# Two-layer gated cross-attention kernel: both halves of layer 0 keys begun together, FFN clips moved, final tiles resized

## The edit

- The first halves of the first slabs of both key halves are loaded, split and multiplied with context slice 0, then the rest with slice 1 (step `KF`). Then the slabs of the two halves alternate. x is loaded after six slabs instead of four, and turned after one more slab. More of the second half's products come after the first half's norms begin.
- `WARM` is 5, not 12.
- `WP` 5 and 6 stand ahead of `LN` 1, and no longer wait for xn; the last slab's clip on VectorE is placed earlier.
- The final column tiles are 512, 384 and 128 wide instead of 384, 384 and 256.
- `HIGHS_AT` and `LOWS_AT` are new lists (left out here).

```diff
--- before.py
+++ after.py
@@ -24,7 +24,7 @@
 KVLEN = CTX + QLEN
 KVPAD = KVLEN + 1
 CPAD = CTX + 1
-WARM = 12
+WARM = 5
 G = 4
 GQ = G * QLEN
 BANK = 512
@@ -37,7 +37,7 @@
 EX, RANK = 8, 16
 NW = EX + EX * RANK
 LIMIT = 448.0
-UP_COLS = (slice(0, 384), slice(384, 768), slice(768, HID))
+UP_COLS = (slice(0, 512), slice(512, 896), slice(896, HID))
 UPS = len(UP_COLS)
 SMALL = 2 + 4 + EX
 FACTOR = float(EX) * (32.0 / 16.0)
@@ -194,36 +194,46 @@
             put("XH", n, q)
 
     L0, L1 = LAYERS
-    put("FIRST", 0)
-    put("CH", 0)
-    put("CH", 1)
+    for m in range(2):
+        put("FIRST", m)
+        put("CH", m)
     for i in range(1, PAIRS):
         put("CH", 2 * i)
         put("CH", 2 * i + 1)
     put("LN", 0)
     put("XN", 0)
-    for c in range(CHUNKS):
-        for j in range(PAIRS):
-            multiply(("wk0", c, j), "KV", "k", c, j)
-            if (c, j) == (0, PAIRS - 1):
-                turn_x(0)
-            if (c, j) == (1, 0):
-                for i in range(PAIRS):
-                    multiply(("wk0", 0, i), "KX", 0, i)
-                put("KN", 0, CT)
-                put("KS", 0, CT)
-                multiply(("wk0", 1, 0), "KX", 1, 0)
-            if c == 1:
-                if j in (1, 2):
-                    for t in (2 * j - 2, 2 * j - 1):
-                        put("KT", 0, t)
-                        put("KH", 0, t)
-        tiles = KVT if c else CT
-        for t in range(tiles):
+    def normed_keys(c, tiles):
+        for t in tiles:
             put("KN", c, t)
             if t:
                 put("KS", c, t - 1)
-        put("KS", c, tiles - 1)
+        if tiles[-1] == (KVT if c else CT) - 1:
+            put("KS", c, tiles[-1])
+
+    def turned_keys(c, tiles):
+        for t in tiles:
+            put("KT", c, t)
+            put("KH", c, t)
+
+    for m in range(2):
+        multiply(("wk0", m, 0), "KF", m)
+    multiply(("wk0", 0, 1), "KV", "k", 0, 1)
+    multiply(("wk0", 1, 1), "KV", "k", 1, 1)
+    multiply(("wk0", 0, 2), "KV", "k", 0, 2)
+    turn_x(0)
+    multiply(("wk0", 0, 3), "KV", "k", 0, 3)
+    normed_keys(0, range(CT))
+    for i in range(PAIRS):
+        multiply(("wk0", 0, i), "KX", 0, i)
+    put("KN", 0, CT)
+    put("KS", 0, CT)
+    for i in range(2):
+        multiply(("wk0", 1, i), "KX", 1, i)
+    turned_keys(0, range(2))
+    multiply(("wk0", 1, 2), "KV", "k", 1, 2)
+    turned_keys(0, range(2, KVT))
+    multiply(("wk0", 1, 3), "KV", "k", 1, 3)
+    normed_keys(1, range(KVT))
     for j in range(PAIRS):
         multiply(("wv0", 0, j), "KV", "v", 0, j)
         tops(j)
@@ -257,10 +267,10 @@
     for h in range(2):
         output(L0, L0.groups - 1, h)
     final_output(L0, range(2, G))
+    put("WP", 5)
+    put("WP", 6)
     put("LN", 1)
     put("XN", 1)
-    for k in range(5, KS - 1):
-        put("WP", k)
     for j in range(PAIRS):
         if j == PAIRS - 1:
             turn_x(1)
...
 CLIPS_AT = (
-    412,
+    399,
 )
...
@@ -354,7 +364,7 @@
     return queue + [(kind, n) for _, n, kind in left]
 
 
-SLAB_STEPS = ("KV", "KX", "VB", "Q", "WO", "WE", "P1", "FF", "FE", "CS", "LOW", "UP")
+SLAB_STEPS = ("KF", "KV", "KX", "VB", "Q", "WO", "WE", "P1", "FF", "FE", "CS", "LOW", "UP")
 
 
 def flamingo(nc, io):
@@ -453,7 +463,8 @@
     loaded = [sem(f"slab_loaded{r}") for r in range(RAWS)]
     wf_loaded = [sem(f"wf_loaded{k}") for k in range(KS)]
     c_loaded = [sem(f"ctx_loaded{k}") for k in range(KS)]
-    first_loaded, first_high, first_low = sem("first_loaded"), sem("first_high"), sem("first_low")
+    first_loaded = [sem(f"first_loaded{m}") for m in range(2)]
+    first_high, first_low = sem("first_high"), sem("first_low")
     x_loaded, small_loaded, stored = sem("x_loaded"), sem("small_loaded"), sem("stored")
     made, padded, padded1, gated = sem("consts_made"), sem("keys_padded"), sem("keys1_padded"), sem("gated")
     w_high, w_low, w_clipped, last_clipped = (sem(f"w_{n}") for n in ("high", "low", "clipped", "clipped_last"))
@@ -594,19 +605,26 @@
                 sp.dma_start(c_raw[:, k, :], io["ctxT"][:, k, :]).then_inc(c_loaded[k], 16)
 
 
-            sp.dma_start(raw_of(ring[0])[:, 0:BANK], source(ring[0])[:, 0:BANK]).then_inc(first_loaded, 16)
-            load_context(0)
-            sp.dma_start(raw_of(ring[0])[:, BANK:SLAB], source(ring[0])[:, BANK:SLAB]).then_inc(loaded[0], 16)
-            load_context(1)
-            for i in range(1, PAIRS):
-                load(i)
-                load_context(2 * i)
-                load_context(2 * i + 1)
+            for m in range(2):
+                sp.dma_start(raw_of(ring[m])[:, 0:BANK], source(ring[m])[:, 0:BANK]).then_inc(first_loaded[m], 16)
+                load_context(m)
+            for m in range(2):
+                sp.dma_start(raw_of(ring[m])[:, BANK:SLAB], source(ring[m])[:, BANK:SLAB]).then_inc(loaded[m], 16)
+            load(2)
+            load_context(2)
+            load_context(3)
+            load(3)
+            load(4)
+            load_context(4)
+            load_context(5)
+            load(5)
+            load_context(6)
+            load_context(7)
             sp.dma_start(x_sb[:], io["x"]).then_inc(x_loaded, 16)
             sp.dma_start(small[:], io["small"]).then_inc(small_loaded, 16)
             dead = (("S", 0, 3, G - 1), scored, (0,)), (("PV", 0, 3), weighted, (3, 4)), (("S", 0, 5, G - 1), scored, (1,)), \
                 (("S", 0, 7, G - 1), scored, (2,)), (("PV", 0, 7), weighted, (5, 6, 7))
-            for n in range(PAIRS, len(ring)):
+            for n in range(PAIRS + 2, len(ring)):
                 for event, done, places in dead:
                     if n == due(event):
                         sp.wait_ge(done, at[event])
@@ -635,8 +653,6 @@
                     slab = ("wf", e[1])
                     if at[e] == 1:
                         pool.wait_ge(most_chain, 6)
-                    if e[1] == 5:
-                        pool.wait_ge(x_spread, 2)
                     wait_loaded(pool, slab)
                     pool.tensor_scalar(raw_of(slab), raw_of(slab), w_scl[:], LIMIT, ALU.mult, ALU.min).then_inc(w_clipped, 1)
                 elif e[0] == "LN":
@@ -736,21 +752,22 @@
                         if n == 3 and i == 1:
                             done.then_inc(x_turned, 1)
                     done.then_inc(x_turned, 1)
+                elif e[0] == "KF":
+
+                    m = e[1]
+                    for c in range(2):
+                        if m == 0:
+                            pe.wait_ge(first_low, c + 1)
+                        else:
+                            wait_split(pe, ("wk0", c, 0))
+                        if c == 0:
+                            pe.wait_ge(c_low, m + 1)
+                        for t in range(CT):
+                            done = product(KV_BANKS["k", c][t][0:CR, :], [tile(t, hl, m) for hl in range(2)], slab_tile(("wk0", c, 0), m, BANK), m == 0, False)
+                    done.then_inc(multiplied, 1)
                 elif e[0] == "KV":
                     kind, c, j = e[1:]
                     slab = (f"w{kind}0", c, j)
-                    if slab_no[slab] == 0:
-
-                        for m in range(2):
-                            if m == 0:
-                                pe.wait_ge(first_low, 1)
-                            else:
-                                wait_split(pe, slab)
-                            pe.wait_ge(c_low, m + 1)
-                            for t in range(CT):
-                                done = product(KV_BANKS[kind, c][t][0:CR, :], [tile(t, hl, m) for hl in range(2)], slab_tile(slab, m, BANK), m == 0, False)
-                        done.then_inc(multiplied, 1)
-                        continue
                     wait_split(pe, slab)
                     if (kind, c) == ("k", 0):
 
@@ -761,7 +778,7 @@
                                 done = product(KV_BANKS[kind, c][t][0:CR, :], [tile(t, hl, k) for hl in range(2)], slab_tile(slab, m, BANK), False, k == KS - 1)
                         done.then_inc(multiplied, 1)
                         continue
-                    tiles = range(CT) if (kind, c, j) == ("k", 1, 0) else range(2) if (kind, c) == ("v", 1) and j >= 2 else range(KVT)
+                    tiles = range(CT) if (kind, c, j) == ("k", 1, 1) else range(2) if (kind, c) == ("v", 1) and j >= 2 else range(KVT)
                     for t in tiles:
                         out = KV_BANKS[kind, c][t]
                         if j == 0 and (kind, c) == ("v", 0):
@@ -999,8 +1016,9 @@
                     act.wait_ge(c_loaded[i], 16)
                     act.activation(cT[:, 0, i, :], c_raw[:, i, :], ACT.Copy).then_inc(c_high, 1)
                 elif e[0] == "FIRST":
-                    act.wait_ge(first_loaded, 16)
-                    act.activation(high_of(slabs[0])[:, 0:BANK], raw_of(slabs[0])[:, 0:BANK], ACT.Copy).then_inc(first_high, 1)
+                    m = e[1]
+                    act.wait_ge(first_loaded[m], 16)
```

(8 more changed lines are left out.)

## The program it belongs to

```python
x = x + tanh(g_xattn[0]) * L0_xattn(layernorm(x), ctx)   # 32 heads, 8 kv heads, dim 128
x = x + tanh(g_ffn[0])   * L0_ffn(layernorm(x))
x = x + tanh(g_xattn[1]) * L1_xattn(layernorm(x), ctx)   # 16 heads, 4 kv heads, dim 96
x = x + tanh(g_ffn[1])   * L1_ffn(layernorm(x))
# L0_xattn
k = rms_norm((concat([ctx, latents]) @ Wk).heads, k_norm_w)       # 375 + 112 rows, 1024 deep
v = (concat([ctx, latents]) @ Wv).heads
out = softmax(rms_norm(latents @ Wq) @ k.T / sqrt(128)) @ v @ Wo
# L0_ffn
x_scale = 448 / max(|x|);  w_scale = 448 / max(|W|)
out = clip(x * x_scale, -448, 448) @ clip(W * w_scale, -448, 448) / (x_scale * w_scale)
# L1_ffn: a router's softmax over 8 experts of rank 16
out = 2 * sum_h scores[h] * ((x @ A[h].T) @ B[h].T),  scores = 8 * softmax(x @ Wr.T + br)
```

## The kernel as it stood

| what | value |
|---|---|
| time, median of 3 runs | 380.4 us (379.9 to 380.65) |
| the profiled execution's own time | 381.31 us |
| its span, slowest core | 379.4 us (cores 376.9 to 379.4) |
| TensorE matmul busy | 367.3 us, 97% |
| VectorE / ScalarE / GpSimd busy | 298.3 / 249.9 / 67.8 us |
| TensorE in the chain that ended last | 76% |
| warm-up: 24 recorded identity products | 1.81 to 6.36 us |
| granted clock, 5 to 10 / 10 to 15 / 15 to 20 us | 1.00 / 0.70 / 0.95 |
| DMA engines' busy share, same stretches | 0.92 / 0.99 / 1.03 |
| VectorE's three last additions | 1.53 us from 375.25 |

### One profiled run, no edit

The page is one execution under the profiler, slowest core; times in us unless marked ns, Lnnn a source line. Parts: engine busy times, 40 slices in busy tenths (PEclk is TensorE's granted clock), DMA queues, the critical chain, the costliest instruction groups (busy, mean ns, idle before and its releaser), DMA issues.

```text
span 379.4 us, 5155 instructions; the slowest of 8 cores (376.9 to 379.4 us)
## 1 busy us (share of the span) xinstructions
PE 367.3 (97%) x1861; PEld 302.6 (80%) x1861; DVE 298.3 (79%) x450; ACT 249.9 (66%) x425; POOL 67.8 (18%) x50
## 2 busy tenths in 40 slices
PE   7899999999999999999999999999988999999995
PEld 6687777887778787878787878988967997887774
DVE  1658647649877798989898989796799979889785
ACT  2626523254684889798898795962573888898941
POOL 1003114000301010101181435831711000000000
PEclk9899999999999999999999999999999999999999
DMA  7992723367951995989997667875910995956001
GB/s 176 282 340 80 250 82 105 111 229 182 308 172 18 335 292 175 279 221 315 268 318 190 228 159 244 218 202 171 287 40 0 232 294 182 220 184 212 0 1 50
DMA packets 23082, 72.57 MB, mean 191 GB/s; under 512 B 2640, under 2 KB 4000, under 8 KB 23056
## 3 DMA queue, kind: packets, MB, share of 16 engines
q1 hardware_dynamic: 23056, 72.24, 63.8%
HBM read 71.77 MB, written 0.46 MB: 190 GB/s over the span
## 4 chain that ended last, share of the span: by engine, by line
PE 76%; DVE 10%; ACT 8%; DMA 2%; issue 1%; POOL 1%; SPq 0%; DVEq 0%; ACTq 0%
PE bank L675 16%; PE bank L676 16%; PE bank L677 16%; PE bank L855 5%; PE bank L686 4%; PE bank L682 4%; PE bank L683 4%; PE bank L875 3%; PE bank L872 2%; DVE w_lo L1121 2%; PE bank L873 2%; ACT probs L1068 2%; DMA c_raw<-ctxT 2%; ACT probs L1072 2%; DVE wf_lo_values L1139 1%
## 5 line engine op out<-in xcount | busy, mean ns | idle before, releaser
L1121 DVE TENSOR_TENSOR w_lo<-w_raw,w_hi 128x1024 fp32r<-128x1024 f32 (+3 forms) x128 | 140.0, 1128 | 22.0 <-ACT w_hi L1018 17.6
L1018 ACT ACTIVATE w_hi<-w_raw 128x1024 fp32r<-128x1024 f32 (+3 forms) x127 | 121.3, 989 | 27.6 <-DMA w_raw<-wq 9.7
L675 PE MATMUL bank<-w_hi,xT 128*112 128x512 f32 (+1 forms) x148 | 55.7, 376 | 0.0
L677 PE MATMUL bank<-w_hi,xT 128*112 128x512 f32 (+1 forms) x148 | 55.6, 376 | 0.0
L676 PE MATMUL bank<-w_lo,xT 128*112 128x512 f32 (+1 forms) x144 | 54.0, 375 | 0.0
L675 PE MATMUL bank<-w_hi,cT 128*125 128x512 f32 (+1 forms) x120 | 47.4, 395 | 2.7 <-DVE w_lo L1121 2.7
L676 PE MATMUL bank<-w_lo,cT 128*125 128x512 f32 (+1 forms) x120 | 46.7, 389 | 0.0
L677 PE MATMUL bank<-w_hi,cT 128*125 128x512 f32 (+1 forms) x120 | 46.5, 388 | 0.0
L1068 ACT ACTIVATE probs<-bank,nmax 112x487 f32<-112x487 f32 x48 | 31.4, 667 | 5.3 <-DVE nmax L1272 5.0
L665 POOL TENSOR_SCALAR probs<-probs,rinv 112x487 f32<-112x487 f32 x12 | 8.3, 689 | 129.5 <-DVE rinv L1277 129.5
L677 PEld LDWEIGHTS bank<-w_hi,xT 128*112 128x112 f32 x148 | 25.8, 174 | 5.8
(11 more groups left out here) (173 smaller groups left out, 690.2 us busy)
## 6 DMA issues: line engine op xcount, KB each, us to landing
w_raw<-wo SPq DMA_DIRECT2D x44, 512.0 KB, 6.9
w_raw<-wq SPq DMA_DIRECT2D x32, 512.0 KB, 7.0
w_raw<-wq SPq DMA_DIRECT2D x16, 384.0 KB, 6.9
w_raw<-wv SPq DMA_DIRECT2D x8, 512.0 KB, 5.9
w_raw<-wf SPq DMA_DIRECT2D x8, 512.0 KB, 5.9
w_raw<-wk SPq DMA_DIRECT2D x7, 512.0 KB, 11.6
w_raw<-wv SPq DMA_DIRECT2D x8, 384.0 KB, 4.7
wf_raw_values<-wf SPq DMA_DIRECT2D x5, 512.0 KB, 6.4
```

Source lines behind the costliest of these rows:

```text
L675: pe.matmul(out, stat[0], mov[0], start=start, stop=False)
L677: return pe.matmul(out, stat[1], mov[0], start=False, stop=stop)
L1018: act.activation(high_of(slab)[:, begun:], raw_of(slab)[:, begun:], ACT.Copy).then_inc(w_high, 1)
L1121: return dve.tensor_tensor(out, raw, f32(high), ALU.subtract)
```

## Expected

TensorE, busy 97% of the span, was taken to bound the kernel. Start -2.4, x and key norms +0.3, FFN +0.8 sum to -1.3 us, giving 379.1 us, 8 times in 10 within 377.4 to 381.3.

## Timing with the edit

The edit hardly moved the run time (+0.26%).

The changed kernel took 381.07 us (median of 22 runs, 380.29 us the fastest); the kernel before took 380.25 us beside it. The ratio is 1.0026, with a 95% interval of 1.0018 to 1.0034: slower by about 1 us, where 379.1 us had been forecast.

The account below looks back on a forecast made before the run.

Parts of the forecast that it names:

- The start was to give 2.4 us back: Layer 0 keys: a 2.7 us gap and a 1.6 us slow stretch cost 4.3 us; 2.4 us of it expected back.
- x and the key norms at 0.3 us: Start: x comes some 3.5 us later behind two more slabs; this and key tiles normed late cost 0.3 us.
- The FFN was priced at a loss of 0.8 us: Before the FFN: TensorE now waits about 2.1 us and no longer waits 1.28, a loss of 0.8 us.
- a gain of 1.3: Before the FFN: with clips ahead of the LN, TensorE's 1.28 us wait for the values behind them goes.
- a late rstd at 2.1: Before the FFN: GpSimd makes rstd after the clips, 4 us later; with 0.8 us slack TensorE waits about 2.1 us.
- The final tiles were counted as nothing: End of the kernel: the final tiles move the same number of columns, so no time was counted.

## Review

### Why the prediction was wrong

**The main cause.** The change is slower because, in the queues of VectorE and GpSimd, it puts splits and clips that TensorE does not need yet, some of them still waiting for their slabs, ahead of work that TensorE waits for. The traces show three places: the low part of oT, the attention output of layer 0's last group, behind five weight splits (TensorE waits 1.6 us on every core; with three of the splits moved behind it the mean core fell from 377.80 to 376.63 us), the first LN behind the split of a slab that is loaded after x (with that split moved the mean core fell by 0.45 us), and the FFN's rstd behind two clips that start when their slabs land. With oT put right, this last order spread TensorE's stage up to the FFN over 24.9 to 27.0 us; with rstd ahead of the clips it was 26.02 to 26.04 us, and what that alone is worth in time lies within the noise (380.55 against 380.91 us, intervals that overlap). With all three put in order the mean core was 376.77 us and the kernel took 379.99 us, ratio 0.9987 (0.9978 to 0.9996) to the kernel before, where the change as made has 1.0026 (1.0018 to 1.0034). So these orders make it slower than before. That even this kernel is not as fast as forecast has three reasons in the traces: the start (below), 1.3 us that TensorE waits for xn since a clip now slows a split ahead of it, and 0.3 us of the final tiles.

**The start was to give 2.4 us back and gave nothing.** This is the step that failed. The prediction counted a gap for data of 2.7 us and a slow stretch of 1.6 us there and expected 2.4 us of them back from keys of both halves. It took the gap of 2.70 us and the slow stretch of 1.6 us from the slowest core of one execution. Only two of the eight cores had that slow stretch; the others had gaps of 1.3 to 2.5 us in all and reached the values' first product at 55.9 to 56.7 us, these two at 57.8 and 57.9 us. From the first key product to the first product of the values the mean core took 49.98 us before and 49.97 us after. The products of the second key half do fill the gap, but with the short warm-up all cores now run their first products 0.43 us apart instead of 0.23, at the lower clock level, and lose 1.1 to 2.3 us: about what the gap had cost. The values' first product began at 56.9 us on average, against 56.7. The prediction did not price the change of the warm-up at all. By itself the short warm-up is harmless: the kernel before with it took 379.84 us, ratio 0.9986 (0.9973 to 0.9999), since there the slow products end in the gap for data. In the changed kernel nothing stands behind them to take them up: with 16 products, two cores that ran at the full clock from the first key product on took 48.0 and 48.9 us for that stretch. Nor can the long warm-up be put back: with 24 products the changed kernel took 398.25 us.

**x and the key norms at 0.3 us.** The size is near, the mechanism wrong, so the size is luck. TensorE waited 0 to 1.9 us for the normed x on different cores (0.5 us on the mean core), but not for x's landing: with x loaded one slab earlier the kernel took 381.56 us, no better than 381.07. VectorE's queue held the LN behind a split. Moving that split brought the LN's statistics from 25.7 to 28.4 us forward to 22.7 to 25.9 us and took the wait away on all cores. No new wait for a key tile was seen.

**The FFN was priced at a loss of 0.8 us: a gain of 1.3 and a late rstd at 2.1.** The gain came: the wait of 1.28 us for the clipped weights is gone, and the stage from the turn of xn to the FFN's last low part is 1.04 us shorter. The late rstd did not show in the changed kernel, where TensorE waited 0.2 us for xn, because oT had already made the LN 1.6 us later. It stood behind that wait: with oT in time one core waited 2.2 us for xn and another hardly at all, by when their slab had landed. That mechanism was right, and it acts on some cores and not on all. The prediction's own 2.1 us does not follow from what it gives: 4 us later less 0.8 us of slack is 3.2. In the trace of before, rstd was ready at 264.98 us and first used at 265.84, and with that slack too one gets 2.3. The two stages up to the FFN's last low part changed by +1.85 and -1.04 us, together +0.8: the forecast size, reached by luck, since the loss in it is the wait for oT.

**What the prediction did not look at.** The lists of the splits' places were left out of the sum. They cost 1.6 us at oT. That the stages behind the FFN are 1.8 us shorter is also most likely theirs, since nothing else in the diff touches these stages but the last tiles; no run isolates it. The final tiles were counted as nothing since they move as many columns. The three additions did take 1.53 us in both kernels, but from the first product of the last matrix to the end of the span the changed kernel took 5.38 us instead of 5.05, on every core: the wider first tile delays the first addition by 0.16 us and the last store goes out 0.11 us later behind its addition. That is 0.33 us of the 1 us of slowdown.

### What to carry to other kernels

Where every engine works through one queue in order, a split or a clip that is not needed yet, above all one that waits for a transfer, must stand behind whatever TensorE needs next, and a change of order has to be read at each such place, not only where the diff's new steps are. Price a gap over all cores, not from the slowest core of one execution: what is rare on a core is still often on the slowest of eight, and what a fix brings to the mean core (1.17 us here) need not reach the slowest (0.05 us). A wait that is taken away can uncover another one of the same size right behind it (1.6 us for oT, then up to 2.2 us for xn).

### What the runs showed of the hardware

**A fall of the clock to 0.81 that one change of the warm-up brings.** With 24 warm-up products and the key products following each other without a gap, the granted clock of the profiled execution was 0.81 on all eight cores from about 12 to about 175 us, and 1.00 afterwards under the same load; the kernel took 398.25 us. Of the six executions, one had two cores that kept the full clock and one had a die whose mean clock was 0.817 over the whole run. With 10 products, at the lower clock level until 10 to 13 us, single executions had some cores at a mean clock of 0.85 to 0.92 (one of 22 of the changed kernel). With the same 24 products but a gap of 1 to 3 us after the first nine (the kernel before) the profiled execution does not show it, and 3 of 23 others had two neighbouring cores at a mean clock of 0.92. With 16 products two neighbouring cores had a mean clock of 0.92 in four of six runs. What decides it was not found. The Trainium skill, "TensorE: Matmul & The Clock Gate", section "Seeing it yourself", tells of a peak-current limiter that takes a die to 13/16 of the clock within about 5 to 20 us of a third core on it starting dense products. The level, 0.81, and the moment, about 5 us after the first key products, agree; that the limiter holds while the load lasts does not, since the clock came back at 175 us with TensorE busy 122 of the next 124 us. That three cores with dense products bring it does not agree either: in its profiled execution the kernel before has all eight at 0.996 to 1.000. Nor does it always take a whole die, as the pairs at 0.92 show.

**A split slowed by a clip that begins beside it.** In both kernels with rstd ahead of the clips, a clip on GpSimd began 0.4 us into VectorE's split of an FFN weight slab, and the split took 2.56 us instead of 1.23. In the changed kernel the same split, on core 1, lay wholly inside a running clip and took its usual time:

```profile
266.00 1.23 DVE L1158 SCALAR_TENSOR_TENSOR wf_lo_keys<-wf_raw_keys,w_hi 128x1024 fp32r<-128x1024 f32 x1 [0.23 <-ACT w_hi L1033]
```

```profile
260.25 7.38 POOL L657 TENSOR_SCALAR wf_raw_values<-wf_raw_values,w_scl 128x1024 f32<-128x1024 f32 x2 [11.33 <-DMA wf_raw_values<-wf]
```

In the kernel with only the low part of oT moved, the subtraction of the mean took 1.61 us instead of 0.75 on one core beside a clip, and 0.75 us on another beside one. The clips took 3.7 to 6.7 us each over the two kernels. The Trainium skill, "SBUF — State Buffer", section "SBUF: two separate sides", says that VectorE and GpSimd share one pair of ports as an exclusive lock, which a VectorE instruction with two SBUF inputs takes against a GpSimd one that reads SBUF, and that whichever starts first holds it for its whole instruction while the other fully blocks. That the two can slow each other agrees. That the later one waits for the whole of the other does not: the split of 1.23 us above ran to its end inside a clip that had begun before it, and the split of 2.56 us ended 1.5 us before the clip beside it. What decides when they slow each other was not found.
